# Second half of a graph layer: who normalises the loaded tiles and who copies the transposed rows

### Which function is being tuned?

```python
N, E, H, L = (50000, 25000, 128, 5)
src, dst = (edge_index[0], edge_index[1])
h = x
for l in range(L):
    agg = jax.ops.segment_sum(h[src], dst, num_segments=N)
    z = h + agg
    z = jax.nn.relu(_bn(z @ W1[l] + b1[l], g1[l], be1[l])) @ W2[l] + b2[l]
    z = _bn(z, g2[l], be2[l])
    if l < L - 1:
        z = jax.nn.relu(z)
    h = z
```

### Which lines change?

The plain windows (odd i) are normalised on GpSimd, by two `tensor_scalar` instructions: multiply and add, then maximum with 0, the second waiting for the first. ScalarE normalises the edge windows alone, still makes all copies to `yT`, and takes the copy to `ho` of each fourth window (3, 7, 11, ...), behind its copy to `yT` of the step; VectorE makes the other three. The tiles of normalised input become four instead of three, and those of outgoing rows six instead of seven. A load waits for GpSimd's first instruction on the buffer's earlier tile.

```diff
--- before.py
+++ after.py
@@ -1678,12 +1678,14 @@
 
     final = layer == m.a["L3_gnn_W1"].shape[0] - 1
     t = lambda k: tile(m, EW + k)
-    RZ, RO = 5, 7
-    zin, act_t, ho = [t(k) for k in range(0, RZ)], [t(k) for k in range(RZ, RZ + 3)], [t(k) for k in range(RZ + 3, RZ + 3 + RO)]
-    yT = [t(RZ + 3 + RO + k) for k in range(4)]
+    RZ, RO = 5, 6
+    zin, act_t, ho = [t(k) for k in range(0, RZ)], [t(k) for k in range(RZ, RZ + 4)], [t(k) for k in range(RZ + 4, RZ + 4 + RO)]
+    yT = [t(RZ + 4 + RO + k) for k in range(4)]
     bY, bS = m.ps[0:4], m.ps[4:8]
-    names = "w ld0 ld1 ld2 ld3 ld4 a py pz yt hv bs " + " ".join(f"st{k}" for k in range(RO))
+    names = "w ld0 ld1 ld2 ld3 ld4 a half ap py pz yt hv hw bs " + " ".join(f"st{k}" for k in range(RO))
     order = [w for pair in zip(range(EW), range(EW, NW)) for w in pair]
+    by_act = lambda i: i % 4 == 3
+    copied = lambda i: len([k for k in range(i + 1) if by_act(k) == by_act(i)])
     with semaphores(nc, "gin2", names) as s, nc.Block() as block:
         ld, st = [s[f"ld{k}"] for k in range(RZ)], [s[f"st{k}"] for k in range(RO)]
 
@@ -1693,13 +1695,13 @@
 
             def load(k):
                 c = J * parts(EW + k)
-                after(sp, s["a"], 2 * (k - RZ) + 2)
+                after(sp, s["half"], k - RZ + 1)
                 sp.dma_start(zin[k % RZ][:, 0:c], m.Z1[k * P:(k + 1) * P, 0:c]).then_inc(ld[k % RZ], 16)
 
             def store(i):
                 w = order[i]
                 p = parts(w)
-                sp.wait_ge(s["hv"], i + 1)
+                sp.wait_ge(s["hw"] if by_act(i) else s["hv"], copied(i))
                 out = m.XZ[:, P:2 * P] if final else m.HA
                 sp.dma_start(quads(out, w * WIN, p), jview(ho[i % RO], p)).then_inc(st[i % RO], 16)
 
@@ -1712,24 +1714,35 @@
             for u in range(RO):
                 sp.wait_ge(st[u], 16 * len(range(u, NW, RO)))
 
+        @block.gpsimd
+        def _(pool):
+            for k in range(PW):
+                i, c = 2 * k + 1, J * parts(EW + k)
+                pool.wait_ge(ld[k % RZ], 16 * (k // RZ + 1))
+                after(pool, s["pz"], i - 3)
+                x = act_t[i % 4][:, 0:c]
+                nc.gpsimd.tensor_scalar(x, zin[k % RZ][:, 0:c], m.scale[:], m.shift[:], ALU.mult, ALU.add).then_inc(s["half"], 1)
+                pool.wait_ge(s["half"], k + 1)
+                nc.gpsimd.tensor_scalar(x, x, 0.0, None, ALU.max).then_inc(s["ap"], 1)
+
         @block.scalar
         def _(act):
-            for i in range(NW + 1):
-                if i < NW:
-                    w = order[i]
-                    c = J * parts(w)
-                    if w >= EW:
-                        k = w - EW
-                        act.wait_ge(ld[k % RZ], 16 * (k // RZ + 1))
-                    after(act, s["pz"], i - 2)
-                    x = tile(m, w) if w < EW else zin[(w - EW) % RZ]
-                    nc.scalar.activation(act_t[i % 3][:, 0:c], x[:, 0:c], ACT.Relu, bias=m.shift[:], scale=m.scale[:]).then_inc(s["a"], 1)
-                if i >= 1:
+            for i in range(NW + 2):
+                if i < NW and i % 2 == 0:
+                    after(act, s["pz"], i - 3)
+                    nc.scalar.activation(act_t[i % 4], tile(m, order[i]), ACT.Relu, bias=m.shift[:], scale=m.scale[:]).then_inc(s["a"], 1)
+                if 1 <= i < NW + 1:
                     c = J * parts(order[i - 1])
                     act.wait_ge(s["pz"], i)
                     after(act, s["py"], i - 4)
                     after(act, s["bs"], i - 4)
                     nc.scalar.activation(yT[(i - 1) % 4][:, 0:c], bS[(i - 1) % 4][:, 0:c], ACT.Copy).then_inc(s["yt"], 1)
+                if i >= 2 and by_act(i - 2):
+                    k = i - 2
+                    p = parts(order[k])
+                    act.wait_ge(s["py"], k + 1)
+                    after(act, st[k % RO], 16 * (k // RO))
+                    nc.scalar.activation(ho[k % RO][:p], bY[k % 4][:p], ACT.Copy).then_inc(s["hw"], 1)
 
         @block.tensor
         def _(pe):
@@ -1737,14 +1750,15 @@
             for i in range(NW + 2):
                 if i < NW:
                     c = J * parts(order[i])
-                    pe.wait_ge(s["a"], i + 1)
+                    pe.wait_ge(s["ap"] if i % 2 else s["a"], i // 2 + 1)
                     after(pe, s["yt"], i - 3)
-                    nc.tensor.matmul(bS[i % 4][:, 0:c], m.w_sb[:], act_t[i % 3][:, 0:c], start=True, stop=True).then_inc(s["pz"], 1)
+                    nc.tensor.matmul(bS[i % 4][:, 0:c], m.w_sb[:], act_t[i % 4][:, 0:c], start=True, stop=True).then_inc(s["pz"], 1)
                 if i >= 2:
                     k = i - 2
                     p = parts(order[k])
                     pe.wait_ge(s["yt"], k + 1)
-                    after(pe, s["hv"], k - 3)
+                    if k >= 4:
+                        pe.wait_ge(s["hw"] if by_act(k) else s["hv"], copied(k - 4))
                     for j in range(J):
                         x = nc.tensor.transpose(bY[k % 4][:p, j * P:(j + 1) * P], yT[k % 4][:, j * p:(j + 1) * p], m.ident[:])
                     x.then_inc(s["py"], 1)
@@ -1757,7 +1771,7 @@
                     c = J * parts(w)
                     v.wait_ge(s["yt"], i + 1)
                     nc.vector.bn_stats(m.stats[:, w * 6:w * 6 + 6], yT[i % 4][:, 0:c]).then_inc(s["bs"], 1)
-                if i >= 2:
+                if i >= 2 and not by_act(i - 2):
                     k = i - 2
                     p = parts(order[k])
                     v.wait_ge(s["py"], k + 1)
```

### Where does the old version spend its time?

The page is one execution under the profiler, slowest core; times in us unless marked ns, Lnnn a source line. Parts: engine busy times, 40 slices in busy tenths (PEclk is TensorE's granted clock), DMA queues, the critical chain, the costliest instruction groups (busy, mean ns, idle before and its releaser), DMA issues. The chain is left out here.

```text
span 7693.1 us, 74256 instructions
## 1 busy us (share of the span) xinstructions
PE 4275.6 (56%) x20057; PEld 2661.1 (35%) x20057; DVE 4478.7 (58%) x8717; ACT 2871.2 (37%) x5457; POOL 3900.9 (51%) x3932
## 2 busy tenths in 40 slices
PE   0000000578667769596488877766868677867200
PEld 0000000467454334242255555544444444444100
DVE  2000122577895575857944455567878787878543
ACT  0000133344444324243422233334767676757200
POOL 5677677767445527073044322245261707163577
PEclk9999999999888999898599988889999999999655
DMA  1000244788895345353544455556767666667544
GB/s 45 9 1 2 69 148 148 227 274 259 265 292 161 101 123 136 82 142 107 155 127 128 124 163 161 161 182 192 248 191 245 206 229 205 230 204 216 173 152 146
DMA packets 1094582, 1236.33 MB, mean 161 GB/s; under 512 B 167725, under 2 KB 700109, under 8 KB 1094048
## 3 DMA queue, kind: packets, MB, share of 16 engines
q1 hardware_dynamic: 805110, 782.02, 32.1%
q0 software_dynamic: 141120, 282.98, 14.2%
q10 hardware_dynamic: 147946, 166.58, 6.3%
HBM read 729.67 MB, written 501.42 MB: 160 GB/s over the span
## 5 line engine op out<-in xcount | busy, mean ns | idle before, releaser
L690 POOL DMA_INDIRECT pool<-HA,src x1568 | 1551.5, 989 | 1802.7 <-POOLq L57 1122.4
L90 PE MATMUL ps<-ident,pool 128*128 128x128 f32 (+1 forms) x5684 | 917.0, 292 | 1926.5 <-DMA pool<-XH 1085.7
L90 PEld LDWEIGHTS ps<-ident,pool 128*128 128x128 f32 (+1 forms) x5684 | 692.1, 149 | 2431.7 <-issue 2036.6
L697 DVE TENSOR_TENSOR_SCAN ps<-keep,ps 128x512 f32<-128x512 bf16 x392 | 506.4, 1292 | 528.7 <-ACT ps L1570 271.3
L690 POOL DMA_INDIRECT pool<-HB,src x392 | 380.8, 972 | 709.0 <-PE ps L1336 415.0
L620 ACT ACTIVATE pool<-pool,wide 128x128 f32<-128x128 f32 x1372 | 548.8, 480 | 489.9 <-DVE wide L612 480.6
L690 POOL DMA_INDIRECT pool<-HC,src_c x392 | 440.8, 1124 | 456.4 <-POOLq L57 337.5
L579 DVE BATCH_NORM_STATS2 wide<-pool 128x6 f32<-128x128 f32 x1372 | 284.8, 279 | 624.4 <-DMA pool<-in_x_dram 622.4
L1368 DVE TENSOR_TENSOR pool<-pool,ps 128x512 f32<-128x512 f32 x392 | 261.2, 682 | 568.7 <-ACT pool L1466 286.7
L703 DVE SCALAR_TENSOR_TENSOR pool<-keep,ps 128x512 f32<-128x512 bf16 x539 | 365.4, 678 | 389.8 <-PE ps L959 389.3
L1742 PE MATMUL ps<-pool,w_sb 128*128 128x512 f32 x980 | 516.7, 611 | 61.5 <-DMA w_sb<-in_L_gnn_W_dram 48.5
(11 more groups left out here) (258 smaller groups left out, 9851.5 us busy)
## 6 DMA issues: line engine op xcount, KB each, us to landing
pool<-HA SPq DMA_DIRECT2D x728, 256.0 KB, 2.7
HA<-pool SPq DMA_DIRECT2D x388, 256.0 KB, 2.6
HA<-pool ACTq DMA_DIRECT2D x340, 256.0 KB, 3.3
Z<-pool SPq DMA_DIRECT2D x240, 256.0 KB
pool<-Z SPq DMA_DIRECT2D x240, 256.0 KB
pool<-XH SPq DMA_DIRECT2D x194, 256.0 KB, 5.4
HB<-pool ACTq DMA_DIRECT2D x194, 256.0 KB, 2.1
pool<-HB SPq DMA_DIRECT2D x194, 256.0 KB, 3.8
```

The source lines that it names most:

```text
L90: t = nc.tensor.transpose(out[:, j * p:(j + 1) * p], tile[:p, j * P:(j + 1) * P], ident[:p, :p])
L690: pool.indirect_dma_start(out=out[:, j, :], out_offset=None, in_=table, in_offset=bass.IndirectOffsetOnAxis(ap=cols[:, w * J + j:w * J + j ...
L697: return nc.vector.tensor_tensor_scan(out, m.keep[:, w * WIN:(w + 1) * WIN], x, 0.0 if before is None else before[:, WIN - 1:WIN], ALU.mul ...
```

### How fast was the old version?

| | before |
|---|---|
| time, median of 3 | 7687.62 us (7678.42 to 7695.88) |
| the profiled execution's own time, its span | 7694.8 us, 7693.1 us |
| mean granted TensorE clock | 0.897 of full speed |
| PE busy over the span | 4275.6 us (56%) |
| DVE busy | 4478.7 us (58%) |
| ACT busy | 2871.2 us (37%) |
| POOL busy | 3900.9 us (51%) |
| normalisation L1726, 490 on ACT | 393.9 us, 804 ns each |
| copy to `yT` L1732, 490 on ACT | 290.6 us, 593 ns each |
| `bn_stats` L1759, 490 on DVE | 339.2 us, 692 ns each |
| copy to `ho` L1765, 490 on DVE | 329.3 us, 674 ns each |

### Faster or slower?

New time over old: 1.024, so slower.

| | before | after |
|---|---|---|
| time, median | 7689.99 us (7678.42 to 7695.88, 4 runs) | 7874.34 us (7866.28 to 7877.3, 4 runs) |
| ratio | 1 | 1.024, 95% interval 1.0222 to 1.0258 |
| profiled span | 7693.1 us | 7874.7 us |
| mean granted clock | 0.897 | 0.900 |

The kernel became 184 us slower. Lines have moved in the new kernel: the product is L1755, the transposes L1763, ScalarE's normalisation L1733, its copy to `yT` L1739, its copy to `ho` L1745, VectorE's copy to `ho` L1779, GpSimd's two instructions L1724 and L1726.

A forecast was written before the change was run, and what follows sets the result against it. The prediction took TensorE as the bound, at 1.30 us a window. Stalls of 178 us, less about 15 us of hidden load waits, gave +163 us: 7850 us, range 7785 to 7920.

The forecast's parts named there:

- ScalarE's place for the copy: At steps i = 5, 9, 13, ... ScalarE copies rows before normalising window i+1, which TensorE needs next: 178 us lost.
- The length of one stall: From transposes' start to next product: 1.99 us where it was 0.44, so TensorE loses 1.55 us each time.
- The count of 115: TensorE's stalls behind ScalarE's copy: 23 times in each of five layers, 178 us in all.
- The credit for hidden load waits: Slower windows hide some of the 29.5 us of waits for loads: about 15 us taken off the loss.
- GpSimd should keep up: GpSimd has two windows, over 2.6 us, for two instructions of at most 1.15 us each, so it adds no wait.
- The rival to the forecast: ScalarE's late copy is not waited for; TensorE stays at 1.30 us, some 20 us saved: 7667 us; faster by over 0.2%: 0.07.
- The other worry: The granted clock falls in TensorE's new gaps, pushing the time further up, towards 7920 us; no chance of its own given.

### Why was the prediction right, and where its terms were off?

The prediction said 7850 us, 7785 to 7920, slower by ScalarE's place for the copy; the kernel took 7874.34 us against 7689.99 us.

**The main cause of the measured outcome is ScalarE's order.** ScalarE's copy of the rows of window k to `ho` (k = 3, 7, 11, ...) stands in ScalarE's program ahead of the normalisation of window k+3, and waits for the transposes of window k, after which TensorE's very next instruction is the product of window k+3. In 115 places TensorE stood still from those transposes until ScalarE had copied and then normalised; its waits for that normalisation were 159.4 us, and the interval between products there grew from 1.298 to 2.847 us, by 177.5 us in sum, of 182.9 us that the five second halves grew. With ScalarE's copies added alone to the kernel before, and GpSimd idle, it took 165 us more (ratio 1.0215, 1.0198 to 1.0232).

**TensorE was the bound, as the prediction said.** It was busy 24.69 of 25 us in the kernel before, at the granted clock 1.00, which is the 2.4 GHz level. With the whole change kept, but ScalarE's copy one step later in its order and each load issued one plain window earlier, ScalarE's busy time per 25 us fell from 24.10 to 20.43 us, and the kernel took 0.9998 of the time before (0.9989 to 1.0008). What the change takes off ScalarE and VectorE buys no time here.

**The length of one stall was right.** The prediction put 1.99 us between the start of the transposes and the next product; it is 1.98 us in the trace (5423.96 to 5425.94). The count of 115 was right too: 178 us foretold, 177.5 us found.

**The credit for hidden load waits came in, but two prices were left out.** The prediction took off 15 us because slower windows give loads more time. Apart from the stalls, and from each layer's first interval, the intervals between products stood 27.2 us above 1.298 us a window before and 12.0 us after, once the restarts below are set aside: 15.2 us less. That these are load waits is an inference, but with ScalarE's copy added alone ScalarE's waits for loads fell from 29.5 to 13.1 us. The first missing term is a price of each restart: the first two products behind a stall start 1.40 us apart instead of 1.30, about 0.10 x 115 = 12 us. The second is GpSimd's latency at the start of each layer, where the first plain window has nothing in front of it to hide it: five intervals of 19.2 us in sum instead of 10.9, 8 us. These 20 us are most of the 24 us between the forecast and the result; 2 us more are the kernel before, which took 7689.99 us over all its runs and not the 7687.62 us from which the forecast started.

**"GpSimd should keep up" was wrong as it was argued.** The rate came out right by luck: the prediction put each of GpSimd's two instructions at 1.15 us at most, scaled from 286 ns for 128 columns, 2.3 us for both, and both took 2.34 us; but the multiply and add takes 0.77 us and the maximum with 0 1.485 us, over the stated bound. The Trainium skill, "GPSIMD Engine Reference", section 3.1, puts the best case of a tight loop without branching at 768 ns for 512 elements. The multiply and add took just that for 512 columns (768 ns median), but 621 ns for the 336 columns of the last window, where the same rate would give 504 ns (an estimate from the page's figure), so the agreement holds at one width only; the maximum took nearly twice the figure, and the measurement decides.

What failed is the question itself: it was not the rate, 2.34 us in 2.60 us, but the latency inside a loop, from the issue of a load through its landing, GpSimd, the product and the rows' store, behind which the next load is issued. With GpSimd's part alone this loop took 8.97 us for six windows (medians of its pieces: 3.47 + 3.06 + 2.34 + 0.05 us), where TensorE alone needs 7.8 us. With ScalarE's 0.80 us in the place of GpSimd's 2.34 us it would be 7.4 us, an estimate from the same medians, and it fits: in the kernel before a load was issued 4.42 us ahead of its product. With GpSimd's part alone the kernel took 105 us more (1.0142, 1.0125 to 1.0159), and with each load then issued one plain window earlier none of it (0.9999, 0.9989 to 1.0008).

**Why that error did not show in the forecast.** This was luck. ScalarE's stalls make four windows last about 6.85 us (2.85 + 1.40 + 1.30 + 1.30), and six of them 9.4 or 11.1 us, with one stall or two among them; both are more than the 9.0 us that the load loop needs. So in the whole change TensorE waits only 9.1 us for GpSimd, in six waits, of which five are those of each layer's first plain window. ScalarE's copies alone cost 165 us, GpSimd's part alone 105 us, and the two together 184 us. That is also why moving ScalarE's copy one step later gave back 100 us and not all: 84 us stayed (1.0107, 1.009 to 1.0124), and TensorE's waits for GpSimd rose from 9.1 to 65.3 us. A forecast that had found only GpSimd's part would have had the sign and more than half of the loss, and the wrong cause.

**The rival to the forecast,** that ScalarE's copy would not be waited for, needed the rows to be free earlier; ScalarE stood idle before each of its 120 copies, for 1.14 us in the one shown and 136.9 us in all. The other worry, a clock that falls in the gaps, did not come: the granted clock stayed 1.00 in the five stretches of 25 us from 5375 to 5500 us, and 0.900 over the span against 0.897 before.

### What carries over to other kernels?

Before work is moved off an engine, ask which engine has no idle time in a steady stretch; if it is another one, the best result is no change. Then write down, for each engine that gets new work, what stands behind the new instruction in its program order and who needs that next: where the bound engine has no slack, an instruction that waits for the end of the pipeline should not stand ahead of one that feeds its beginning, and one step of shift can be worth more than the work itself. And when a slower engine takes over a step between a load and its use, add its latency to the whole loop from buffer to buffer, not only its rate to its own column, and issue the loads earlier to match. Undo each part alone, too: two waits on one path cover each other, so the waits in the profile of both tell of only one.

### What did the runs show of the hardware?

- GpSimd's `tensor_scalar` on 128x512 f32 took 768 ns with multiply and add from two per-partition operands, but 1485 ns with a single maximum against the immediate 0, in place, in every kernel with GpSimd's part. For 336 columns they took 621 and 1044 ns: from 336 to 512 columns the first grew by 0.15 us and the second by 0.44 us. Why the form with less arithmetic takes twice as long wasn't tried.
- VectorE's instructions kept their length beside a GpSimd that was busy 21.54 of 25 us: the copy to `ho` 674 ns and the statistics 694 ns, with GpSimd's work and without it.
- After a stall TensorE's next two products start 1.40 us apart instead of 1.30 us, at a granted clock of 1.00. In the rows shown the weight load of the first one begins together with it (5425.94) and not 0.11 us ahead (5422.99 against 5423.10), and the product lasts 1.13 us instead of 1.02.
